# One normalisation chain for the last four groups, and another order of z copies, conversions, moments and mask sums in a graph layer

**Trace summary.** The page is one execution under the profiler, slowest core; times in us unless marked ns, Lnnn a source line. Parts: engine busy times, 40 slices in busy tenths (PEclk is TensorE's granted clock), DMA queues, the critical chain, the costliest instruction groups (busy, mean ns, idle before and its releaser), DMA issues.

```text
span 281.5 us, 4029 instructions
## 1 busy us (share of the span) xinstructions
PE 273.7 (97%) x1508; PEld 167.1 (59%) x1508; DVE 228.8 (81%) x401; ACT 179.4 (64%) x152; POOL 60.9 (22%) x163
## 2 busy tenths in 40 slices
PE   8999797999999999999999999999999999999994
PEld 8877664866866874444444444444444444468883
DVE  3786778778864879689969889998979999699876
ACT  2538977998764865585658656665865566585140
POOL 2478988860000211001011000101000000200000
PEclk9999999999999999999999999999999999999999
DMA  7996044137433499999999999999999999993022
GB/s 250 415 423 259 0 149 151 41 119 289 171 129 149 147 365 321 395 424 428 404 392 360 411 421 405 399 346 415 403 419 421 412 388 375 419 380 154 37 95 96
DMA packets 14404, 82.86 MB, mean 294 GB/s; under 512 B 1776, under 2 KB 2288, under 8 KB 6192
## 3 DMA queue, kind: packets, MB, share of 16 engines
q1 hardware_dynamic: 11808, 73.93, 66.9%
q0 software_dynamic: 2576, 8.67, 7.8%
HBM read 78.38 MB, written 4.21 MB: 293 GB/s over the span
## 4 chain that ended last, share of the span: by engine, by line
PE 79%; POOL 8%; DVE 3%; issue 3%; DMA 3%; ACT 3%; SPq 0%; DVEq 0%
PE bank L801 58%; PE bank L780 9%; PE bank L756 6%; PE bank L747 5%; DMA xs<-x_nat 3%; POOL guess L304 2%; PE bank L736 1%; POOL square_sum L294 1%; DVE w_all L609 1%; ACT xs L364 1%; ACT mask L394 1%; POOL newton_a L308 1%; POOL newton_a L314 1%; POOL newton_b L311 1%; DVE w_all L612 1%
## 5 line engine op out<-in xcount | busy, mean ns | idle before, releaser
L801 PE MATMUL bank<-mask,ops 128*128 128x512 f16 (+1 forms) x896 | 171.1, 352 | 0.0
L394 ACT ACTIVATE mask<-raw,steep_bias 128x2048 f16<-128x2048 int32 x64 | 125.5, 1997 | 45.5 <-PE bank L801 37.0
L801 PEld LDWEIGHTS bank<-mask,ops 128*128 128x128 f16 x896 | 87.4, 98 | 82.1 <-issue 0.6
L527 DVE TENSOR_TENSOR mask<-mask 128x1024 f16<-128x1024 f16 x32 | 22.0, 686 | 14.9 <-ACT mask L394 14.9
L756 PE MATMUL bank<-h_t,w_all 128*128 128x512 f32 x64 | 29.2, 597 | 3.0 <-ACT parts L373 3.0
L780 PE MATMUL bank<-mask,ops 128*128 128x256 f16 x224 | 25.4, 273 | 0.0
L747 PE MATMUL bank<-w_all,h_t 128*128 128x256 f32 x112 | 25.3, 379 | 0.0
L780 PEld LDWEIGHTS bank<-mask,ops 128*128 128x128 f16 x224 | 21.8, 98 | 5.2 <-issue 2.9
L355 POOL DMA_DIRECT2D out<-parts x12 | 6.5, 546 | 85.0 <-DVE parts L622 85.0
L747 PEld LDWEIGHTS bank<-w_all,h_t 128*128 128x128 f32 x112 | 21.0, 190 | 4.0 <-issue 0.7
L532 DVE TENSOR_TENSOR mask<-mask 128x1024 f16<-128x1024 f16 x32 | 22.2, 693 | 1.1
(11 more groups left out here) (113 smaller groups left out, 212.3 us busy)
## 6 DMA issues: line engine op xcount, KB each, us to landing
raw<-adj_t SPq DMA_DIRECT2D x64, 1024.0 KB, 8.0
xs<-x_nat SPq DMA_DIRECT2D x8, 512.0 KB, 10.1
parts<-x_t POOLq DMA_DIRECT2D x3, 1024.0 KB, 8.9
out<-parts POOLq DMA_DIRECT2D x8, 256.0 KB, 6.6
h_t<-rd_dram POOLq DMA_DIRECT2D x3, 512.0 KB, 8.2
out<-parts SPq DMA_DIRECT2D x4, 256.0 KB, 2.1
mask<-w_own SPq DMA_DIRECT2D x1, 515.0 KB, 6.3
mask<-w_near SPq DMA_DIRECT2D x1, 512.0 KB, 4.1
```

Source lines behind the costliest of these rows:

```text
L394: nc.scalar.activation(mask[:, u % RING, A11:A22 + 1, s * COLS:(s + 1) * COLS], raw[:, step % RAWS, :].rearrange("p (q n) -> p q n", q=4), ...
L527: nc.vector.tensor_tensor(m[:, S1], m[:, A21], m[:, A22], ALU.add).then_inc(s1_ready, 1)
L801: last = nc.tensor.matmul(product_out(b, p), ops[:, o, t, part, :], mask[:, u % RING, slot, left:left + WIDTHS[b]], start=(t == 0 and part ...
```

**Timings so far.**

| | before |
|---|---|
| time, median of 3 | 283.11 us |
| the profiled execution's own time | 283.24 us |
| span of its profile | 281.5 us |
| TensorE (PE) busy | 273.7 us, 97% |
| VectorE (DVE) busy | 228.8 us, 81% |
| ScalarE (ACT) busy | 179.4 us, 64% |
| GpSimd (POOL) busy | 60.9 us, 22% |
| one conversion (L394, ACT) | 1997 ns |
| one sum of mask quadrants (L527, DVE) | 686 ns |
| one copy of s (L383, ACT) | 678 ns |
| one of four moments of a group (L459, DVE) | 411 ns |

**Reference program.**

```python
h = max(layernorm(x), 0)                       # x: 4096 x 256, f32
mask = (adj > 0)                               # adj: 4096 x 4096, int32
deg = sum(mask, axis=1)
agg = mask @ h / max(deg, 1)
self_f = h @ W_self + b_self                   # weights: 256 x 256
nb_f = agg @ W_nb + b_nb
out = concat([self_f, nb_f]) @ W_comb + b_comb # W_comb: 512 x 256
return x + relu(out)
```

**Patch.** ScalarE now runs the conversions of a group between the z copies and the normalisation of group g + 2, and most conversions move a group later; steps 8 and 9 come after the last group. The four GpSimd chains of groups 4 to 7 become one chain on tiles four times as wide, which waits for the moments of group 7. VectorE takes the moments of groups 5 to 7 earlier, ahead of the first two low parts. The mask sums of units 0 to 2 move to other groups and ahead of the low part. The diff is given without the declarations of the new tiles and semaphores.

```diff
@@ -38,8 +38,9 @@
 LAST = (3, 11, 19, 27, 31)
 UNITS = 32
 LAG = 3
-CONVERSIONS = ((), (0,), (1,), (2,), (3, 4), (5, 6), (7,), (8, 9))
-SUMS = {2: 0, 4: 1, 5: 2}
+CONVERSIONS = ((), (), (0,), (1,), (2, 3), (4,), (5, 6), (7,))
+SUMS = {3: 0, 5: 1, 6: 2}
+WIDE = 4
 RAWS = 4
 RING = 3
 
@@ -318,6 +332,47 @@
                     pool.wait_ge(rstd_ready, 2 * g + i + 1)
                 nc.gpsimd.tensor_tensor(shift[:, g, :], mean_neg[:], rstd[:, g, :], ALU.mult).then_inc(shift_ready, 1)
 
+            def wide_normaliser():
+                pool.wait_ge(moments_ready, GROUPS)
+                last = slice(WIDE, GROUPS)
+                m = moments[:, last]
+                nc.gpsimd.tensor_tensor(wide_a[:, last], m[:, :, :, 1], m[:, :, :, 4], ALU.subtract)
+                nc.gpsimd.tensor_tensor(wide_mean[:, last], m[:, :, :, 1], m[:, :, :, 4], ALU.add)
+                nc.gpsimd.tensor_tensor(wide_b[:, last], m[:, :, :, 2], m[:, :, :, 5], ALU.add).then_inc(wide_sums_ready, 1)
+                pool.wait_ge(wide_sums_ready, 1)
+                nc.gpsimd.tensor_scalar(wide_var[:, last], wide_b[:, last], 1.0 / D, EPS, ALU.mult, ALU.add)
+                nc.gpsimd.tensor_scalar(wide_guess[:, last], wide_a[:, last], 0.5, None, ALU.mult).then_inc(wide_gap_ready, 1)
+                pool.wait_ge(wide_gap_ready, 1)
+                nc.gpsimd.tensor_tensor(wide_a[:, last], wide_guess[:, last], wide_guess[:, last],
+                                        ALU.mult).then_inc(wide_between_ready, 1)
+                pool.wait_ge(wide_between_ready, 1)
+                nc.gpsimd.tensor_tensor(wide_var[:, last], wide_a[:, last], wide_var[:, last],
+                                        ALU.add).then_inc(wide_var_ready, 1)
+                pool.wait_ge(wide_var_ready, 1)
+                nc.gpsimd.tensor_tensor(wide_guess[:, last], wide_var[:, last],
+                                        half_neg[:, :].rearrange("p (g q) -> p g q", g=1)
+                                        .broadcast_to([P, GROUPS - WIDE, 4]), ALU.pow).then_inc(wide_guess_ready, 1)
+                pool.wait_ge(wide_guess_ready, 1)
+                for i in range(2):
+                    target = (wide_guess, rstd)[i]
+                    nc.gpsimd.tensor_tensor(wide_a[:, last], wide_var[:, last], wide_guess[:, last],
+                                            ALU.mult).then_inc(wide_newton_ready, 1)
+                    pool.wait_ge(wide_newton_ready, 3 * i + 1)
+                    nc.gpsimd.tensor_tensor(wide_b[:, last], wide_a[:, last], wide_guess[:, last],
+                                            ALU.mult).then_inc(wide_newton_ready, 1)
+                    pool.wait_ge(wide_newton_ready, 3 * i + 2)
+                    nc.gpsimd.tensor_scalar(wide_a[:, last], wide_b[:, last], -0.5, 1.5,
+                                            ALU.mult, ALU.add).then_inc(wide_newton_ready, 1)
+                    pool.wait_ge(wide_newton_ready, 3 * i + 3)
+                    nc.gpsimd.tensor_tensor(target[:, last], wide_a[:, last], wide_guess[:, last],
+                                            ALU.mult).then_inc(wide_rstd_ready, 1)
+                    pool.wait_ge(wide_rstd_ready, i + 1)
+                nc.gpsimd.tensor_scalar(wide_b[:, last], wide_mean[:, last], -0.5, None,
+                                        ALU.mult).then_inc(wide_newton_ready, 1)
+                pool.wait_ge(wide_newton_ready, 7)
+                nc.gpsimd.tensor_tensor(shift[:, last], wide_b[:, last], rstd[:, last],
+                                        ALU.mult).then_inc(wide_shift_ready, 1)
+
             nc.gpsimd.memset(steep_bias[:], -STEEP).then_inc(steep_ready, 1)
             nc.gpsimd.memset(zero_col[:], 0.0).then_inc(zero_ready, 1)
             nc.gpsimd.memset(half_neg[:], -0.5).then_inc(half_neg_ready, 1)
@@ -331,8 +386,9 @@
             pool.wait_ge(half_neg_ready, 1)
             pool.wait_ge(var_ready, 1)
             nc.gpsimd.tensor_tensor(guess[:, 0, :], var_eps[:], half_neg[:], ALU.pow).then_inc(guess_ready, 1)
-            for g in range(1, GROUPS):
+            for g in range(1, WIDE):
                 normaliser(g)
+            wide_normaliser()
 
             pool.wait_ge(low_ready, GROUPS)
             pool.dma_start(x_out(0), x_t[:, :, :, x_cols(0)]).then_inc(xt_landed, 16)
@@ -359,7 +415,10 @@
         @block.scalar
         def _(act):
             def normalise(g):
-                act.wait_ge(shift_ready, g + 1)
+                if g < WIDE:
+                    act.wait_ge(shift_ready, g + 1)
+                else:
+                    act.wait_ge(wide_shift_ready, 1)
                 for k in (0, 2, 1, 3):
                     nc.scalar.activation(xs[:, g, k * D:(k + 1) * D], xs[:, g, k * D:(k + 1) * D], ACT.Relu,
                                          bias=shift[:, g, k:k + 1], scale=rstd[:, g, k:k + 1]).then_inc(h_ready, 1)
@@ -419,13 +478,15 @@
             for g in range(1, GROUPS):
                 if g > 1:
                     take_z(g)
+                for step in CONVERSIONS[g]:
+                    convert(step)
                 if g + 2 < GROUPS:
                     normalise(g + 2)
                 take_high(g)
                 take_s(g, 0)
                 take_s(g, 1)
-                for step in CONVERSIONS[g]:
-                    convert(step)
+            convert(8)
+            convert(9)
             for u in range(FIRST[1] + 1, UNITS):
                 convert(2 * u)
                 convert(2 * u + 1)
@@ -658,10 +719,12 @@
             take_ht(1)
             take_moments(3)
             take_moments(4)
+            take_moments(5)
             take_ht(2)
             b_side(1)
+            take_moments(6)
+            take_moments(7)
             take_low(0)
-            take_moments(5)
             take_low(1)
             for g in range(2, GROUPS):
                 b_side(g)
@@ -669,11 +732,9 @@
                     take_ht(g + 1)
                 else:
                     a_side(3)
-                if g + 4 < GROUPS:
-                    take_moments(g + 4)
-                take_low(g)
                 if g in SUMS:
                     a_side(SUMS[g])
+                take_low(g)
             for u in range(FIRST[1], UNITS):
                 a_side(u)
                 for b in range(BLOCKS - 1):
```

More of the change, by code:

```diff
@@ L96, in gnn_kernel @@
         shift = sb("shift", [P, GROUPS, 4], F32)
+        wide_a = sb("wide_a", [P, GROUPS, 4], F32)
+        wide_b = sb("wide_b", [P, GROUPS, 4], F32)
+        wide_mean = sb("wide_mean", [P, GROUPS, 4], F32)
+        wide_var = sb("wide_var", [P, GROUPS, 4], F32)
+        wide_guess = sb("wide_guess", [P, GROUPS, 4], F32)
         steep_bias = sb("steep_bias", [P, 1], F32)
@@ L164, in gnn_kernel @@
         x_landed = [sem(f"x_landed{g}") for g in range(GROUPS)]
+        wide_sums_ready = sem("wide_sums_ready")
+        wide_gap_ready = sem("wide_gap_ready")
+        wide_between_ready = sem("wide_between_ready")
+        wide_var_ready = sem("wide_var_ready")
+        wide_guess_ready = sem("wide_guess_ready")
+        wide_newton_ready = sem("wide_newton_ready")
+        wide_rstd_ready = sem("wide_rstd_ready")
+        wide_shift_ready = sem("wide_shift_ready")
         near_landed = sem("near_landed")
```

**Outcome.** New time over old: 1.0249, so slower.

The kernel became slower: 290.40 us (median of 4, 289.92 to 291.15) against 283.13 us of the kernel before in the same job, a ratio of 1.0249 with a 95% interval of 1.0229 to 1.0269. The profiled execution took 291.15 us, its span is 289.4 us.

What follows compares the result with a forecast made beforehand. TensorE was taken to bound the kernel from 44.66 us on. 283.1 + 2.6 (later s matmuls of group 3, saved z waits included) + 2.5 (mask sums) = 288.2 us; predicted 288.0 us, range 285.0 to 290.5.

Steps and rivals of the forecast that it cites:

- Slower, because the first group of four must wait for the last one's moments: Group 4's normalisation must wait for the moments of group 7, on TensorE's path; chance of a slower kernel 0.88.
- The shift at about 41.5 us: GpSimd's wide chain starts at about 30.9 us, two VectorE subtracts hold it until about 34.9, shifts ready near 41.5 us.
- perhaps two more: Power in GpSimd's wide chain: 1.04 us for four elements a partition, perhaps two us more for sixteen.
- 5.75 us from the shift to the s matmuls of group 3: ScalarE's normalisation (2.07 us), high cast (1.67) and two s copies (0.6 each) precede z; s matmuls start at 47.3 us.
- Only waits, no slower TensorE: On TensorE from 44.66 us on, whatever shifts its work shifts the end by as much; no clock term.
- 2.5 us of waits for mask sums: TensorE reaches the mask sums of pairs 0 and 1 early, waiting about 1.6 and 0.9 us for S2.
- 3.0 us saved at the z copies: Two TensorE waits behind a 2.0 us conversion can go: 1.44 us before 35.05 and 1.58 us before 44.66.

**Why the direction was right and the size was short.**

The main cause is the wide 1/std chain: it starts only after the moments of group 7 and ends at 44.12 us, where the narrow chain of group 4 had ended at 37.4 us, and TensorE stands 6.98 us for it. With the four narrow chains put back alone, and all else of the change kept, the kernel took 283.97 us in place of 290.40; with the wide chain and the early moments alone it took 289.94 us.

- **Slower, because the first group of four must wait for the last one's moments.** Right. GpSimd idled 3.10 us until those moments were taken, and ScalarE waited 7.92 us for the shift.
- **The shift at about 41.5 us.** Mis-sized by 2.6 us: it came at 44.12 us. The start (31.32 us, forecast 30.9) and the power of sixteen elements (2.92 us, against 1.04 us for four, "perhaps two more" was allowed) were sized well. The first wide operation, though, was held for 4.88 us, to 36.20 us and not 34.9: the two subtracts ended at 35.10 us, and VectorE's next operations, which also read two tensors, followed with no gap. From there the chain took another 7.9 us where 6.6 was allowed, although the forecast's own parts (5.6 us undisturbed, the first operation's 0.2 included, and two for the power) make 7.6. With one subtract moved behind the chain, the first operation took 1.94 us and the kernel 287.16 us.
- **5.75 us from the shift to the s matmuls of group 3.** The parts named, 2.07, 1.67 and 1.2 us, make 4.9; what the rest stood for was not said. It took 6.34 us (44.12 to 50.46), and 5.4 us (43.58 to 48.97) with the clock kept up by matmuls of no other use. With the late shift these matmuls started 5.8 us later than before the change, where 2.6 was forecast.
- **Only waits, no slower TensorE.** This step failed: the forecast had no term for the clock. Behind the 6.98 us standstill the granted clock was 0.50 from 48.5 to 52.0 us, the eight transposes took 1.94 us (0.87 at full clock) and the eight s matmuls 5.10 us (3.44), 2.7 us more. With seven such matmuls put into the standstill the clock stayed at 1.00 and the kernel took 289.45 us; the traces put the net cost of the lower clock at 1.25 us, as the slow matmuls hid a wait of 0.94 us for mask sums. The Trainium skill, "TensorE: Matmul & The Clock Gate", section "What's actually happening", says that the throttled state is the default and that activity releases it. The traces agree: 0.50 behind the standstill, 1.00 again from 56 us on, and 1.00 with the standstill filled.
- **2.5 us of waits for mask sums.** Mis-sized: 0.53 us, all at unit 1, of the 0.9 us forecast there. At unit 0, where 1.6 us was forecast, the slow matmuls hid the wait; with the clock kept up it was there, 0.94 us.
- **3.0 us saved at the z copies.** Right in mechanism: both waits are gone. With the four narrow chains put back, however, TensorE waits 0.23 and 1.45 us ahead of group 4 and 1.5 us for mask sums in their place. The reordering with the early moments is thus worth nothing here; it measured 0.95 us slower than the kernel before.

The sum forecast 2.6 + 2.5 = 5.1 us; measured were 7.3 us. The sum came nearer than its terms by luck: the mask sums were forecast 2.0 us too high, which made up for part of what the late shift and the lower clock added.

**What to carry to other kernels.**

Joining four short chains into one saves instructions (GpSimd's busy time fell from 60.9 to 43.1 us), but the first consumer then waits for the last producer; if it is the first that bounds the kernel, count the time from the last input to the first output, not the work saved. When a new wait lands on TensorE, look whether its clock falls, add what its matmuls cost at the lower clock behind it, and look what other wait that slowness hides. Before placing a GpSimd chain, look which two-input VectorE operations run beside its first instruction.

**What the runs showed of the hardware.**

The windows view of the kernel after (stretch, its length, busy time and instructions of TensorE, its weight loads, VectorE, ScalarE and GpSimd; granted clock, DMA share, GB/s):

```profile
...
41.00:48.50 7.50, 0.54 (x3) 0.15 (x2) 0.68 (x1) 4.36 (x7) 2.28 (x11) 0.89 0.00 0
48.50:52.00 3.50, 3.48 (x11) 2.47 (x12) 3.38 (x6) 3.50 (x5) 0.00 (x0) 0.50 0.00 0
...
```

- TensorE stood from about 41.5 to 48.5 us and then ran 3.5 us at a granted clock of 0.50, the lower of its two levels (1.2 and 2.4 GHz). With one subtract moved the standstill was 4.40 us, and the clock fell too (0.50 from 44.5 to 48.5 us); with the narrow chains back it was 1.45 us, and the clock stayed at 1.00.
- A GpSimd operation beside VectorE's two-input f32 operations was held until they left a gap. It ended at 36.20 us in the kernel after, where VectorE's stream, unbroken from 31.15 us, has its first gap, of 0.03 us, at 36.11 us (first view below, VectorE); at 34.37 us with the wide chain alone, where VectorE went idle at 34.28 us; at 32.52 us with a single subtract, which ended at 32.43 us. With the narrow chains back an operation of 128 x 4, elsewhere 0.2 us, was held 4.82 us in the same place, so width is not the reason. The Trainium skill says of this pair, "SBUF — State Buffer", section "Who interferes with whom", that a VectorE instruction with two SBUF inputs contends with a GpSimd instruction that reads SBUF; the traces agree, with 4.88, 3.87 and 1.94 us for the same operation. Beside the f16 mask sums of the kernel before no such gap shows (second view, VectorE and GpSimd): an operation that started at 44.88 us ended at 45.53 us, while one sum followed the other.

```profile
...
31.15 3.95 DVE L582 TENSOR_TENSOR ops<-parts,ops 128x1792 f16<-128x1792 f32 x2
...
35.69 0.42 DVE L575 TENSOR_TENSOR parts<-parts 128x256 f32<-128x256 f32 x1
36.14 0.43 DVE L577 TENSOR_TENSOR parts<-parts 128x256 f32<-128x256 f32 x1
...
```

```profile
...
44.79 0.68 DVE L528 TENSOR_TENSOR mask<-mask 128x1024 f16<-128x1024 f16 x1
...
44.88 0.65 POOL L292 TENSOR_TENSOR mean_sum<-moments 128x4 f32<-128x4 f32 x1
...
45.39 0.68 DVE L530 TENSOR_TENSOR mask<-mask 128x1024 f16<-128x1024 f16 x1
...
```

- GpSimd's power grew with the elements, 1.04 us for 128 x 4 and 2.92 us for 128 x 16, while a multiply of these shapes took 0.20 and 0.22 us.
